# Two attention layers: weighted sums in four column quarters of TensorE, and the first projection summed over heads in PSUM

## The chip, the cores and the metric

The kernel runs on one core of a Trainium2 chip. The metric is the time of one execution on the device, in microseconds; the median of three runs is quoted, and one more execution was taken with the profiler.

## The reference

A batch of 32 sequences of 69 tokens (one class token, 36 image patches, 32 text tokens), 256 wide, goes through two transformer layers. What the change touches is the attention of both:

```
# layer 0: 16 heads of 16, causal; the projection WO is 16 x 256 and shared by the heads
A = softmax(where(causal, Q K^T / sqrt(16), -1e5))
Z = einsum('bhqk,bhkd->bhqd', A, V)
out = einsum('bhsd,de->bse', Z, WO) + 16 * bO
# layer 1: the same attention, then a full 256 x 256 projection
out = einsum('bhqk,bhkd->bhqd', weights, v).transpose(0, 2, 1, 3).reshape(B, T, D)
out = out @ c_proj_w + c_proj_b
```

Each attention's result is added to the residual. Layer 0 goes on with a routed feed-forward (8 experts, the best one per token), layer 1 with a quantized one that has a three-tap convolution between its two products.

## The kernel before

All engines run queues written out by hand, with semaphores between them. The work goes by pairs of sequences, 16 pairs, as a software pipeline: each engine's `body(s)` (layer 0) and `body1(s)` (layer 1) is one step, in which it does different stages of several pairs, `live(s, lag, PAIRS)` saying which. What stands first in `body` stands first in the engine's queue. PSUM banks a to h are shared by stages in a fixed cyclic order (`BANKS0`, `BANKS1`); `bank_is_free` and `bank_is_moved` turn that order into semaphore counts.

A pair has four units: two sequences times two halves of eight heads. Per unit TensorE makes the scores (`scores`, banks e and f by turns), VectorE takes the row maximum and subtracts it (`row_max`, `shift_scores`), ScalarE takes the exponential (`exp_scores`), TensorE turns the probabilities (`turn_p`, bank g) and ScalarE copies them to `pt` in two pieces (`move_pt_g`, `move_pt_h`); there are two `pt` buffers. Then `attend(p, u)` makes the weighted sums, one product per head: the turned probabilities of a head (69 x 69) are the stationary operand, and the head's values with a column of ones, and those of the next three heads as padding, are the 68 moving columns. Queries thus stand on partitions, and a head has 16 sums and one row sum beside each other. The first sequence's units go to bank d, the second's to bank h (its semaphore is called i).

VectorE then takes the reciprocal of the row sums (`row_sums`, 69 x 16) and multiplies (`norm_heads_summed` or `norm_heads`, 69 x 256). In layer 0 it sums over heads (`sum_heads`), TensorE turns the sums (`turn_sums`), ScalarE copies them (`move_ot`), and `project_sums` makes one product of 17 rows per sequence, the 17th being the bias. In layer 1 TensorE turns all heads (`turn_o`), ScalarE copies, and `project` makes two products per sequence.

Around this, in layer 0, ScalarE's step holds the norm of the tokens for the router (`norm2_routed`), which waits for GpSimd's `deviation2`, and the copy of the turned tokens (`move_x2`), for which TensorE's `logits` wait. GpSimd's step has the list writes (`list_tokens`, two indirect DMAs), two deviations and four query spreads (`spread_query`), each of which waits for the scores of an earlier unit.

Of the kernel before, what the change touches and what calls it, by code (L numbers as in the profile page):

```python
# [59 lines left out]
    a=[("rank", 6), ("turn_x2", 5), ("logits", 5), ("k", 3), ("turn_x", 2), ("turn_o", 4)],  # L60
# [10 lines left out]
    a=[("turn_x", 1), ("turn_o", 3), ("turn_x2", 4), ("k", 1)],  # L71
# [78 lines left out]
def program(nc, a, out):  # L150
    ctx = ExitStack()
    with ctx:
# [9 lines left out]
        heads_out = [banks["d"][0:T, :], banks["h"][0:T, :]]  # L162
# [26 lines left out]
        o_bias1 = sb("o_bias1", [T, D])  # L189
        wr = sb("wr", [128, KC, E])  # L190
# [20 lines left out]
        values_t = sb("values", [T, (2 * H + AHEAD) * (DH + 1)])  # L211
        vv = values_t[:, 0:2 * H * (DH + 1)].rearrange("t (b h d) -> t b h d", b=2, h=H)
# [8 lines left out]
        rden = sb("rden", [T, 2, H])  # L221
        on = sb("on", [T, 2, D])
        zs = sb("zs", [T, 2, DH + 1])
# [127 lines left out]
        bias_added = sem("bias_added")  # L351
        v_rows_made = sem("v_rows_made")
# [27 lines left out]
        def _(sp):  # L380
# [22 lines left out]
            sp.wait_ge(clears_done, 6)  # L403
            sp.dma_start(wo0[0:DH, :], a["wo0"]).then_inc(attn0_w_in, 16)
            sp.dma_start(wo0[DH:DH + 1, :], a["bo0"].unsqueeze(0)).then_inc(attn0_w_in, 16)
# [84 lines left out]
        def _(pool):  # L490
            S = LS[0]
            nc.gpsimd.memset(values_t[:, :], 1.0).then_inc(clears_done, 1)
            nc.gpsimd.memset(xt[:, :, :, T:TP], 0.0).then_inc(clears_done, 1)
            nc.gpsimd.memset(zs[:, :, DH:DH + 1], float(H)).then_inc(clears_done, 1)
            nc.gpsimd.memset(seen[:, :], 0.0).then_inc(clears_done, 1)
            nc.gpsimd.memset(ot[:, 0, :, :], 0.0).then_inc(clears_done, 1)
            nc.gpsimd.memset(wo0[:], 0.0).then_inc(clears_done, 1)
# [41 lines left out]

            def list_tokens(p):  # L540
# [9 lines left out]
            def body(s):  # L550
                if live(s, 6, PAIRS):
                    list_tokens(s - 6)
# [82 lines left out]
        def _(act):  # L635
            S, BK, order = LS[0], BS[0], BANKS0
            act.wait_ge(clears_done, 6)
            act.activation(table_probe[:], zs[0:1, 0, DH:DH + 1], ACT.Exp).then_inc(table_loaded, 1)
# [40 lines left out]
            def move_ot(S, BK, p, L):  # L679
                act.wait_ge(S["o_turned"], p + 1)  # L680
                wait(act, S["projected"], p)
                if L == 0:
                    act.activation(ot[0:DH + 1, 0, :, 0:T],
                                   banks["a"][0:DH + 1, 0:2 * T].rearrange("p (b t) -> p b t", b=2),
                                   ACT.Copy).then_inc(BK["a"], 1)
                else:
                    act.activation(ot[:, :, :, 0:T],
                                   banks["a"][:, 0:4 * T].rearrange("p (c b t) -> p c b t", c=KC, b=2),
                                   ACT.Copy).then_inc(BK["a"], 1)

# [20 lines left out]
            def move_v(S, BK, p):  # L711
                act.wait_ge(S["v_made"], p + 1)
                wait(act, S["attended"], UNITS * p)
                act.activation(vv[:, :, :, 0:DH], banks["b"][0:T, :].rearrange("t (b h d) -> t b h d", b=2, h=H),
                               ACT.Copy).then_inc(BK["b"], 1)
# [33 lines left out]
            def body(s):  # L749
# [30 lines left out]
                if live(s, 4, PAIRS):  # L780
                    move_ot(S, BK, s - 4, 0)
# [128 lines left out]
            def body1(s):  # L910
# [9 lines left out]
                if live(s, 3, PAIRS):  # L920
                    move_ot(S, BK, s - 3, 1)
# [49 lines left out]
        def _(dve):  # L971
# [51 lines left out]
            heads = [heads_out[b][:, 0:H * (DH + 1)].rearrange("t (h d) -> t h d", h=H) for b in range(2)]  # L1023

            def row_sums(p, b):
# [39 lines left out]
            def move_v(p):  # L1065
                dve.wait_ge(S["v_made"], p + 1)
                wait(dve, S["attended"], UNITS * p)
                if p == 0:
                    dve.wait_ge(attn0_w_in, 16 * 8)
                    dve.wait_ge(clears_done, 6)  # L1070
# [1002 lines left out]
```

## Time and profile before

| | |
|---|---|
| median of three runs | 820.64 us (819.37, 820.64, 826.07) |
| the profiled execution | 822.62 us, its span 820.8 us |
| busy share of the span | TensorE 92%, VectorE 71%, ScalarE 56%, GpSimd 47% |
| mean granted TensorE clock | 0.958 of full |

The span goes from the first to the last instruction. The shares are means over stages with different limits: an embedding and attention stage of layer 0 to about 305 us, the experts to about 430, and layer 1 to the end. In the tables below a product of f32 operands shows as two passes, each with its own load of the stationary operand, and a pass's duration includes what is pipelined, so that the distance between starts, not the duration, is what a pass costs in a row of them.

### The profile page before, as it was taken

The numbers are of one execution on the slowest core, as the hardware profiler recorded it, in microseconds if no ns is written. First come the engines' busy times: TensorE is split into PE (matmuls) and PEld (weight loads), VectorE is DVE, ScalarE is ACT, GpSimd is POOL, SyncE is SP. The second block draws the span as 40 slices with busy tenths as digits, with TensorE's granted clock in tenths as the row PEclk, the third lists the DMA queues.
The fourth block names the chain that finished last, engine by engine and source line by source line (L and its number), as shares of the span: only waits on it lengthen the run. The fifth ranks groups of instructions, "written<-read, shape, count | busy, mean of one in ns | idle before, by whom it ended". The sixth has DMA issues, their size and how long they took to land.

```text
span 820.8 us, 20814 instructions
## 1 busy us (share of the span) xinstructions
PE 754.1 (92%) x7213; PEld 696.5 (85%) x7213; DVE 583.4 (71%) x1452; ACT 460.8 (56%) x1064; POOL 383.6 (47%) x521
## 2 busy tenths in 40 slices
PE   4999999999999968799998999999999999999666
PEld 3999999999999957699998888888888888888555
DVE  1467777777777753144321358899999999999885
ACT  1455555555555532122221567788888888887572
POOL 1434555545556442222214677566666666653100
PEclk9999999999999977899999899999999999999788
DMA  6325321100000301677730000000000000000000
GB/s 179 102 66 205 69 60 16 27 8 9 9 9 16 98 10 38 200 208 212 218 92 21 8 15 11 8 16 15 15 16 16 15 15 16 15 10 8 8 15 14
DMA packets 27444, 43.27 MB, mean 53 GB/s; under 512 B 10553, under 2 KB 21726, under 8 KB 26830
## 3 DMA queue, kind: packets, MB, share of 16 engines
q1 hardware_dynamic: 17933, 33.03, 14.2%
q0 software_dynamic: 5808, 5.63, 3.1%
q10 hardware_dynamic: 3600, 3.28, 1.2%
q8 instruction: 60, 0.98, 0.6%
q14 instruction: 43, 0.34, 0.2%
HBM read 34.04 MB, written 7.88 MB: 51 GB/s over the span
## 4 chain that ended last, share of the span: by engine, by line
PE 59%; DVE 22%; issue 10%; DMA 5%; ACT 2%; POOL 1%; SPq 1%; DVEq 0%; ACTq 0%; POOLq 0%
PE bank_h L1642 6%; PE bank_d L1642 5%; PE bank_f L1618 4%; PE bank_e L1618 4%; PE bank_b L1605 4%; PE bank_a L1594 4%; PE bank_e L1799 3%; PE bank_g L1627 3%; PE bank_c L1653 3%; PE bank_c L1811 3%; PE bank_f L1799 3%; PE bank_d L1811 3%; PE bank_c L1594 3%; DVE diff L990 2%; DVE w L1309 2%
## 5 line engine op out<-in xcount | busy, mean ns | idle before, releaser
L510 POOL TENSOR_TENSOR qbd<-qt,consts_f 128x560 f32<-128x560 f32 x128 | 163.2, 1280 | 171.3 <-PE bank_e L1618 90.4
L657 ACT ACTIVATE prob<-diff 112x345 f32<-112x345 f32 x128 | 62.4, 488 | 33.1 <-DVE diff L990 32.9
L1642 PE MATMUL bank_h<-values,pt 69*69 69x68 f32 x1024 | 76.5, 230 | 3.0 <-ACT pt L674 2.7
L1642 PEld LDWEIGHTS bank_h<-values,pt 69*69 69x69 f32 x1024 | 71.9, 146 | 4.0 <-ACT pt L663 3.4
L1618 PEld LDWEIGHTS bank_e<-kt,qbd 128*112 128x112 f32 x640 | 72.2, 180 | 1.2
L1642 PEld LDWEIGHTS bank_d<-values,pt 69*69 69x69 f32 x1024 | 70.5, 143 | 2.2
L1618 PEld LDWEIGHTS bank_f<-kt,qbd 128*112 128x112 f32 x640 | 72.3, 180 | 0.0
L1618 PE MATMUL bank_e<-kt,qbd 128*112 128x69 f32 x640 | 71.9, 260 | 0.0
L1618 PE MATMUL bank_f<-kt,qbd 128*112 128x69 f32 x640 | 71.9, 260 | 0.0
L1642 PE MATMUL bank_d<-values,pt 69*69 69x68 f32 x1024 | 71.8, 226 | 0.0
L663 ACT ACTIVATE pt<-bank_g 69x336 f32<-69x336 f32 x128 | 57.3, 448 | 21.3 <-PE bank_g L1627 18.8
L1605 PE MATMUL bank_b<-wqkv,xt 128*69 128x256 f32 x256 | 60.8, 381 | 0.0
L518 POOL TENSOR_TENSOR veps<-mv,consts_f 69x2 f32<-69x2 f32 x64 | 12.4, 193 | 103.7 <-DVE mv L1012 60.4
L1627 PE MATMUL bank_g<-consts_f,prob 112*128 112x112 f32 (+1 forms) x384 | 59.6, 264 | 0.3 <-issue 0.3
L574 POOL DMA_INDIRECT diff<-expert_rows,tile_tokens x25 | 23.9, 955 | 76.5 <-PE bank_a L1790 65.2
L674 ACT ACTIVATE pt<-bank_g 32x224 f32<-32x224 f32 x128 | 45.4, 355 | 22.6 <-PE bank_g L1627 18.9
L834 ACT ACTIVATE w<-w,conv 128x138 f32<-128x138 f32 x128 | 55.9, 503 | 2.5 <-DVE w L1259 2.4
L982 DVE TENSOR_REDUCE rowmax<-bank_e 112x5 f32<-112x345 f32 x64 | 32.7, 511 | 28.2 <-PE bank_e L1618 28.0
L723 ACT ACTIVATE xn<-h,shift,rstd 69x256 f32<-69x256 f32 x64 | 34.6, 589 | 23.2 <-POOL shift L525 23.2
L1605 PEld LDWEIGHTS bank_b<-wqkv,xt 128*69 128x69 f32 x256 | 34.3, 141 | 15.6
L592 POOL DMA_INDIRECT base<-expert_results,yrow_i x32 | 40.7, 1272 | 9.8 <-issue 3.7
L522 POOL TENSOR_TENSOR rstd<-veps,consts_f 69x2 f32<-69x2 f32 x64 | 45.0, 703 | 0.0
(220 smaller groups left out, 1884.0 us busy)
## 6 DMA issues: line engine op xcount, KB each, us to landing
w<-in_w SPq DMA_DIRECT2D x25, 512.0 KB, 3.9
w<-in_w SPq DMA_DIRECT2D x1, 4096.0 KB, 14.1
patches<-in_patches SPq DMA_DIRECT2D x16, 222.0 KB, 2.6
expert_results<-prob ACTq DMA_DIRECT2D x25, 128.0 KB
expert_rows<-x SPq DMA_DIRECT2D x16, 138.0 KB
out<-h SPq DMA_DIRECT2D x15, 138.0 KB
f_raw<-in_f SPq DMA_DIRECT2D x2, 1024.0 KB, 8.1
wqkv<-in_wqkv SPq DMA_DIRECT2D x2, 768.0 KB
```

The costliest lines, as they stand in the source:

```text
L510: pool.tensor_tensor(qbd[u % 2][:], q.broadcast_to([128, NG, HPB, QG]), head_mask.unsqueeze(1).unsqueeze(3).broadcast_to([128, NG, HPB, QG ...
L657: act.activation(prob[u % 2][:], diff[u % 2][:], ACT.Exp, scale=DH ** -0.5).then_inc(S["prob_made"], 1)
L663: act.activation(pt[u % 2][:, :, 2:NG, :].rearrange("t h g q -> t g h q"), banks["g"][0:T, 0:3 * SR].rearrange("t (g h q) -> t g h q", g=3 ...
L674: act.activation(pt[u % 2][0:32, :, 0:2, :].rearrange("t h g q -> t g h q"), banks["g"][GS:128, SR:3 * SR].rearrange("t (g h q) -> t g h q ...
L834: act.activation(chunk(yc, j), chunk(hs, j), ACT.Identity, bias=conv[:, 3, j:j + 1], scale=conv[:, 1, j:j + 1]).then_inc(F["conv_mid"], 1)
L1594: ins = mm(banks[bank][:, m * 2 * TP:(m + 1) * 2 * TP], wqkv[:, c, kind * D + m * 128:kind * D + (m + 1) * 128], xt[:, c, :, :].rearrange( ...
L1605: ins = mm(banks["b"][0:T, b * D:(b + 1) * D], xt[:, c, b, 0:T], wqkv[:, c, 2 * D:3 * D], start=c == 0, stop=c == KC - 1)
L1618: ins = mm(sc[:, at, :], qbd[u % 2][:, g, :, :].rearrange("p h q -> p (h q)"), kt[:, m, b, 0:T], start=False, stop=at == NG - 1)
L1627: ins = nc.tensor.transpose(banks["g"][0:n, at * SR:(at + 1) * SR], prob_t[u % 2][0:SR, first:first + n], ident[0:SR, 0:SR])
L1642: ins = mm(heads_out[b][:, hd * (DH + 1):(hd + 1 + AHEAD) * (DH + 1)], pt[u % 2][:, i, :, :].rearrange("k g q -> k (g q)")[:, 0:T], values ...
L1799: ins = mm(banks["ef"[k]][:, j * 128:(j + 1) * 128], w1[:, t % W1_SLOTS, c, j * 128:(j + 1) * 128], xgt[k][:, c * 128:(c + 1) * 128], star ...
L1811: ins = mm(banks["cd"[k]][:, 0:D], ht[k][:, c * 128:(c + 1) * 128], w2[:, bass.ds(e, 1), c, :].rearrange("p e n -> p (e n)"), start=c == 0 ...
```

## The change

In both layers `attend` swaps the operands: the values of a head become the stationary operand, 32 columns wide (16 of values, 16 of zeros, by the parity of the head), and the turned probabilities move, 69 columns. Four pairs of heads go to four column quarters of TensorE, partitions 32j of the output; the two heads of a pair accumulate, each filling its half. A second set of products with a constant of ones in place of values gives the row sums, repeated over the 16 partitions of a head. A unit is 16 products of 32 columns in place of 8. The result stands with heads and their dimension on partitions, as the projection wants it, so the turns (`turn_o`, `turn_sums`) and ScalarE's copy (`move_ot`) go, and VectorE writes `ot` itself. The reciprocal is taken of 128 x (2 x 69), the product is 128 x (2 x 69).

Layer 0's projection has the weight repeated for the eight heads of a half and sums over heads in PSUM, two products per sequence; its bias is scaled once and added to the residual by GpSimd (`add_bias0`), and VectorE's sum of the projection waits for that. The order of units changes in both layers: 0 and 1 follow each other, and 2 and 3.

```
 def attend(p, u):
-    b, half = u // 2, u % 2
+    b, m = u // 2, u % 2
...
-    for i in range(HPB):
-        hd = half * HPB + i
-        first = (b * H + hd) * (DH + 1)
-        ins = mm(heads_out[b][:, hd * (DH + 1):(hd + 1 + AHEAD) * (DH + 1)],
-                 pt[u % 2][:, i, :, :].rearrange("k g q -> k (g q)")[:, 0:T],
-                 values_t[:, first:first + (1 + AHEAD) * (DH + 1)], start=True, stop=True)
+    for n in range(2):
+        for k in range(2):
+            for j in range(4):
+                of_head = v_halves[:, b * H + m * HPB + 2 * j + k].rearrange("t h d -> t (h d)")
+                of_one = cf[0:T, CF.at("one_halves")][:, k * 2 * DH:(k + 1) * 2 * DH]
+                ins = mm(units_out[b][32 * j:32 * j + 32, m, n, 0:T], of_one if n else of_head,
+                         pt[u % 2][:, 2 * j + k, :, :].rearrange("k g q -> k (g q)")[:, 0:T],
+                         start=k == 0, stop=k == 1)
...
+def norm_heads(p, b):
+    dve.wait_ge(S["rden_made"], 2 * p + b + 1)
+    wait(dve, S["projected"], p)
+    dve.tensor_tensor(ot[:, :, b, 0:T], units_out[b][:, :, 0, 0:T], rden1[:, b, :, 0:T],
+                      ALU.mult).then_inc(BK["di"[b]], 1)
+def unit_sums(p, b):
     dve.wait_ge(S["attended"], UNITS * p + 2 * b + 2)
-    dve.reciprocal(rden[:, b, :], heads[b][:, :, DH]).then_inc(S["rden_made"], 1)
+    dve.reciprocal(rden1[:, b, :, 0:T], units_out[b][:, :, 1, 0:T]).then_inc(S["rden_made"], 1)
...
 def project_sums(p):
-    bank_is_moved("a", "turn_o", p)
+    bank_is_moved("d", "attend0", p)
+    bank_is_moved("i", "attend1", p)
     for b in range(2):
-        ins = mm(banks["b"][0:T, b * D:(b + 1) * D], ot[:, 0, b, 0:T], wo0[:], start=True, stop=True)
+        for c in range(KC):
+            ins = mm(banks["b"][0:T, b * D:(b + 1) * D], ot[:, c, b, 0:T], wo0[:], start=c == 0, stop=c == KC - 1)
...
+def add_bias0(p):
+    if p == 0:
+        pool.wait_ge(bias0_scaled, 1)
+    pool.wait_ge(S["x_made"], 2 * p + 2)
+    hp = h[:, 2 * p:2 * p + 2, :]
+    pool.tensor_tensor(hp, hp, o_bias0[:].unsqueeze(1).broadcast_to([T, 2, D]), ALU.add).then_inc(bias0_added, 1)
...
 def add_projected_heads(p):
     dve.wait_ge(S["projected"], p + 1)
+    dve.wait_ge(bias0_added, p + 1)
...
-def sum_heads(p, b):
-    dve.wait_ge(BK["di"[b]], p + 1)
-    wait(dve, S["o_turned"], p)
-    dve.tensor_reduce(zs[:, b, 0:DH], on[:, b, :].rearrange("t (h d) -> t d h", h=H),
-                      X, ALU.add).then_inc(S["o_made"], 1)
```

Three places of the order. First TensorE in a steady step of layer 0, from the second unit's surroundings on (bank_d and bank_h are the units' sums, bank_g the turned probabilities, L1559 the turn of x2, L1714 the logits, L1605 the values); before:

```order
L1627 MATMUL bank_g<-consts_f,prob 69x112
L1627 MATMUL bank_g<-consts_f,prob 128x112 x2
L1642 MATMUL bank_d<-values,pt 69x68 x8
L1559 MATMUL bank_a<-consts_f,x 128x69 x4
L1642 MATMUL bank_h<-values,pt 69x68 x8
L1714 MATMUL bank_a<-wr,x2t 69x8 x4
L1627 MATMUL bank_g<-consts_f,prob 69x112
L1627 MATMUL bank_g<-consts_f,prob 128x112 x2
L1605 MATMUL bank_b<-wqkv,xt 69x256 x4
```

The same place now (the lines are those of the changed kernel: L1625 the units, L1608 the turned probabilities, L1540 the turn of x2, L1691 the logits, L1586 the values):

```order
L1625 MATMUL bank_d<-pt,v_halves 32x69 x8
L1625 MATMUL bank_d<-pt,consts_f 32x69 x8
L1608 MATMUL bank_g<-consts_f,prob 69x112
L1608 MATMUL bank_g<-consts_f,prob 128x112 x2
L1540 MATMUL bank_a<-consts_f,x 128x69 x4
L1691 MATMUL bank_a<-wr,x2t 69x8 x4
L1608 MATMUL bank_g<-consts_f,prob 69x112
L1608 MATMUL bank_g<-consts_f,prob 128x112 x2
L1586 MATMUL bank_b<-wqkv,xt 69x256 x4
```

The turn of unit 2's probabilities has moved behind the second unit, and the third unit, which stood between the turn of x2 and the logits, has gone to the end of the keys, ahead of the fourth.

Then GpSimd in the same step, from the last query spreads to the first deviation (qbd is the spread queries, veps, shift and rstd the deviation's values); before:

```order
L510 TENSOR_TENSOR qbd<-qt,consts_f 128x560 x4
L546 DMA expert_lists<-token_no,slot_i 18560x1 x2
L518 TENSOR_TENSOR veps<-mv,consts_f 69x2
L519 TENSOR_TENSOR shift<-mv,consts_f 69x2
L522 TENSOR_TENSOR rstd<-veps,consts_f 69x2
```

and now, with L546 the new sum and L554 the list writes:

```order
L510 TENSOR_TENSOR qbd<-qt,consts_f 128x560 x4
L546 TENSOR_TENSOR h<-h,o_bias 69x512
L554 DMA expert_lists<-token_no,slot_i 18560x1 x2
L518 TENSOR_TENSOR veps<-mv,consts_f 69x2
L519 TENSOR_TENSOR shift<-mv,consts_f 69x2
L522 TENSOR_TENSOR rstd<-veps,consts_f 69x2
```

The sum of bias and residual stands between the spreads and the list writes, ahead of the deviation.

Last TensorE at the turn of a step of layer 1 (L1618 the scores, L1642 the fourth unit); before:

```order
L1605 MATMUL bank_b<-wqkv,xt 69x256 x4
L1615 MATMUL bank_e<-consts_bf 112x5x69
L1618 MATMUL bank_e<-kt,qbd 112x69 x5
L1642 MATMUL bank_h<-values,pt 69x68 x8
L1615 MATMUL bank_f<-consts_bf 112x5x69
```

and now (L1625 are the third and the fourth unit):

```order
L1586 MATMUL bank_b<-wqkv,xt 69x256 x4
L1596 MATMUL bank_e<-consts_bf 112x5x69
L1599 MATMUL bank_e<-kt,qbd 112x69 x5
L1625 MATMUL bank_h<-pt,v_halves 32x69 x8
L1625 MATMUL bank_h<-pt,consts_f 32x69 x8
L1625 MATMUL bank_h<-pt,v_halves 32x69 x8
L1625 MATMUL bank_h<-pt,consts_f 32x69 x8
L1596 MATMUL bank_f<-consts_bf 112x5x69
```

The third unit has come here from the middle of the step, so that both units of the second sequence stand together.

## Rows read from the trace of the kernel before

**Rows 1.** Three stretches: from:to, length, busy us of each engine, clock, DMA.

```profile
155.95:173.47 17.52, 17.52 (x189) 16.61 (x190) 13.25 (x39) 9.47 (x25) 9.29 (x15) 1.00 0.07 15
475.00:491.00 16.00, 15.92 (x163) 14.20 (x162) 10.01 (x29) 10.41 (x27) 11.75 (x16) 1.00 0.05 12
604.87:625.37 20.50, 19.69 (x205) 17.95 (x204) 20.35 (x49) 17.17 (x39) 13.28 (x16) 1.00 0.06 17
```

**Rows 2.** The chain of waits: start, length, what; first and last of two recurring pieces.

```profile
56.17 1.73 PE bank_b L1605 x8
...
231.45 1.73 PE bank_b L1605 x8
...
522.87 1.28 DVE w L1276
...
748.36 1.28 DVE w L1276
```

**Rows 3.** TensorE in order of time, layer 0: start, busy us, line, passes.

```profile
156.84 1.16 PE L1642 MATMUL bank_d<-values,pt 69*69 69x68 f32 x16
...
159.13 0.41 PE L1559 MATMUL bank_a<-consts_f,x 69*128 69x69 f32 x4
159.38 1.16 PE L1642 MATMUL bank_h<-values,pt 69*69 69x68 f32 x16
160.38 0.61 PE L1714 MATMUL bank_a<-wr,x2t 128*69 128x8 f32 x8
...
168.85 0.28 PE L1677 MATMUL bank_a<-consts_f,zs 69*17 69x69 f32 x2
...
170.15 1.03 PE L1685 MATMUL bank_b<-wo,ot 128*69 128x256 f32 x4
171.02 0.45 PE L1627 MATMUL bank_g<-consts_f,prob 112*69 112x112 f32 x3
```

**Rows 4.** TensorE in order of time at the idle products near the end.

```profile
803.80 1.06 PE L1546 MATMUL bank_g<-consts_f 128*128 128x128 f32 x8
...
804.58 0.28 PE L1546 MATMUL bank_g<-consts_f 128*128 128x128 f32 x1
804.79 0.57 PE L1552 MATMUL bank_g<-consts_f 69*32 69x69 f32 x24
```

**Rows 5.** ScalarE in order of time in the same step of layer 0.

```profile
157.11 1.09 ACT L723 ACTIVATE x<-h,shift,rstd 69x256 f32<-69x256 f32 x2
158.33 0.45 ACT L663 ACTIVATE pt<-bank_g 69x336 f32<-69x336 f32 x1
158.81 0.36 ACT L674 ACTIVATE pt<-bank_g 32x224 f32<-32x224 f32 x1
159.58 0.40 ACT L745 ACTIVATE x2t<-bank_a 128x276 f32<-128x276 f32 x1 [0.42 <-PE bank_a L1559]
```

**Rows 6.** GpSimd in order of time there, and a group of layer 1's like sum.

```profile
169.17 1.14 POOL L510 TENSOR_TENSOR qbd<-qt,consts_f 128x560 f32<-128x560 f32 x1 [0.21 <-PE bank_f L1618]
...
174.32 0.19 POOL L525 TENSOR_TENSOR shift<-shift,rstd 69x2 f32<-69x2 f32 x1
...
L609 POOL TENSOR_TENSOR h<-h,o_bias 69x512 f32<-69x512 f32 x16 | 20.3, 1270 | 0.0
```

**Rows 7.** Groups on VectorE by shape: count, busy us, mean ns of one, idle before.

```profile
L1435 DVE RECIPROCAL qs<-am 69x2 f32<-69x2 f32 x16 | 2.4, 151 | 0.0
L1028 DVE RECIPROCAL rden<-bank_d 69x16 f32<-69x16 f32 x32 | 8.0, 249 | 9.3 <-PE bank_d L1642 8.9
L1213 DVE RECIPROCAL gate<-gate 69x32 f32<-69x32 f32 x1 | 0.3, 349 | 0.0
L1379 DVE TENSOR_TENSOR on<-bank_h,rden 69x256 f32<-69x256 f32 x16 | 6.6, 410 | 0.1
L995 DVE TENSOR_TENSOR v_rows<-v_bias,consts_f 128x138 f32<-128x138 f32 x1 | 0.3, 288 | 0.0
```

**Rows 8.** The page's bytes moved, GB/s in 40 slices of the span.

```profile
GB/s 179 102 66 205 69 60 16 27 8 9 9 9 16 98 10 38 200 208 212 218 92 21 8 15 11 8 16 15 15 16 16 15 15 16 15 10 8 8 15 14
```

More of the change, by code:

```diff
@@ L59 @@
 BANKS0 = dict(
-    a=[("rank", 6), ("turn_x2", 5), ("logits", 5), ("k", 3), ("turn_x", 2), ("turn_o", 4)],
+    a=[("rank", 6), ("turn_x2", 5), ("logits", 5), ("k", 3), ("turn_x", 2)],
     b=[("turn_e", 2), ("v", 3), ("project", 4)],
@@ L161, in program @@
         spread_cols = [banks["d"][:, 0:2 * T], banks["d"][:, 2 * T:4 * T]]
-        heads_out = [banks["d"][0:T, :], banks["h"][0:T, :]]
+        units_out = [banks[k][:, 0:4 * TP].rearrange("p (m n t) -> p m n t", m=2, n=2) for k in "dh"]
         rows = nc.dram_tensor("expert_rows", (ROWS + 1, D), F32, kind="Internal").ap()
@@ L351, in program @@
         bias_added = sem("bias_added")
+        bias0_scaled = sem("bias0_scaled")
+        bias0_added = sem("bias0_added")
         v_rows_made = sem("v_rows_made")
@@ L550, in body @@
             def body(s):
+                if live(s, 3, PAIRS):
+                    add_bias0(s - 3)
                 if live(s, 6, PAIRS):
@@ L1069, in move_v @@
                     dve.wait_ge(attn0_w_in, 16 * 8)
-                    dve.wait_ge(clears_done, 6)
-                dve.tensor_tensor(
-                    vv[:, :, :, 0:DH], banks["b"][0:T, :].rearrange("t (b h d) -> t b h d", b=2, h=H),
-                    v_bias[:].rearrange("t (h d) -> t h d", h=H).unsqueeze(1).broadcast_to([T, 2, H, DH]),
-                    ALU.add).then_inc(BK["b"], 1)
+                    dve.wait_ge(clears_done, 3)
+                    dve.tensor_scalar(o_bias0[:], o_bias0[:], float(H), None, ALU.mult).then_inc(bias0_scaled, 1)
+                for b in range(2):
+                    ins = dve.tensor_tensor(
+                        v_by_parity_out[:, b * HPB:(b + 1) * HPB],
+                        banks["b"][0:T, b * D:(b + 1) * D].rearrange("t (n k d) -> t n k d", k=2, d=DH),
+                        v_bias[:].rearrange("t (n k d) -> t n k d", k=2, d=DH), ALU.add)
+                ins.then_inc(BK["b"], 1)
             scored = banks["a"][0:T, 0:2 * E].rearrange("t (b e) -> t b e", b=2)
@@ L1373, in stats1 @@
                 ins.then_inc(S["stats1_made"], 1)
-            def norm_heads(p, b):
-                wait(dve, S["o_turned"], p)
-                dve.wait_ge(S["rden_made"], 2 * p + b + 1)
-                dve.tensor_tensor(on[:, b, :].rearrange("t (h d) -> t h d", h=H), heads[b][:, :, 0:DH],
-                                  rden[:, b, :].unsqueeze(2).broadcast_to([T, H, DH]), ALU.mult).then_inc(BK["di"[b]], 1)
             def x_max(p):
@@ L1730, in body @@
                     attend(s - 4, 0)
+                    attend(s - 4, 1)
                     turn_p(s - 4, 2)
-                    attend(s - 4, 1)
                 if live(s, 5, PAIRS):
                     turn_x2(s - 5)
-                if live(s, 4, PAIRS):
-                    attend(s - 4, 2)
                 if live(s, 5, PAIRS):
@@ L1744, in body @@
                 if live(s, 4, PAIRS):
+                    attend(s - 4, 2)
                     attend(s - 4, 3)
@@ L1917, in body1 @@
                 if live(s, 3, PAIRS):
+                    attend(s - 3, 2)
                     attend(s - 3, 3)
@@ L1951, in body1 @@
                     hidden_group(s - 4, 0)
-                if live(s, 2, PAIRS):
-                    attend(s - 2, 2)
                 if live(s, 4, PAIRS):
```

90 lines of the change are left out of this document (26 added, 64 removed).

## The prediction

> **What bounds the kernel now.** I read the stretches first. One steady step of the first attention layer lasts 17.52 us and TensorE is busy for all of it, VectorE for 13.25; one steady step of the second lasts 20.50 us, VectorE is busy for 20.35 of it and TensorE for 19.69; an early step of the second layer (475 to 491) is still TensorE's, 15.92 of 16.00, with VectorE at 10.01 [rows 1]. So a saving on TensorE is worth most in layer one, little in layer two, and there every microsecond added to VectorE is paid. The chain of waits gives the counts: layer one's steps recur every 17.53 us from 56.17 to 231.45, ten of them, and three shorter ones follow; layer two's full steps recur every 20.50 us from 522.87 to 748.36, eleven of them [rows 2]. Then I read the order in time on TensorE, ScalarE and GpSimd around the weighted sums of layer one, to see who hands to whom.
>
> **TensorE's products.** An attend unit takes 1.00 us now, from 159.38 to 160.38, for 16 passes, as each f32 product is two passes; that is 62 ns a pass [rows 3]. Four units a step are 4.00 us. Afterwards a unit is 16 products, 32 passes, in four column quarters. The trace has such products, the idle ones of line 1552, of the same 69 x 32 by 69 shape: 24 passes are busy for 0.57 us; one pass lasts 1.16 - 15 x 0.062 = 0.22 by the unit above, so starts are (0.57 - 0.22) / 23 = 15 ns apart [rows 3, 4]. So four run side by side, and 32 passes take 0.48 us: 0.52 saved a unit, 2.08 a step.
>
> Going into quarters costs something: the last full product before them starts at 804.58, the first quarter product at 804.79, 0.21 later, where full ones follow each other by (1.06 - 0.28) / 7 = 0.11 [rows 4]. I take 0.10 us a switch, with 0 and 0.21 as ends, and two runs of units a step give four switches, 0.40 us. The Trainium skill (TensorEngine Tiling (Array Packing), Key Properties) says that changing the tiling mode drains the engine, a rule that speaks against quarters between full products. By that rule a switch costs at least what the gap shows, and at 0.21 a step would lose 0.44 more; the trace agrees in kind, with the 0.10 above.
>
> In layer one the two short transposes go (0.28 us together), and the projection doubles from two products to four: it took 0.87 us, 170.15 to 171.02, and will take 1.74 [rows 3]. TensorE's own sum falls by 2.08 - 0.40 + 0.28 - 0.87 = 1.09 us. In layer two the four turns of the heads go, 0.25 us by the like turn of x2 (159.13 to 159.38) [rows 3]: 2.08 - 0.40 + 0.25 = 1.93.
>
> **Layer one: what is late next.** The order changes with it. Before, the third unit stood between the turn of x2 and the router logits, and its 1.00 us covered ScalarE's copy of x2. Now nothing stands there. Walk from the start of the first unit, at 156.84, as zero. Before, the turn of x2 starts at 2.29, the logits at 3.54 [rows 3]; two units and a turn of probabilities fill the 2.29, so that turn takes 0.29. After: a switch, two units, a switch, the turn: 0.10 + 0.96 + 0.10 + 0.29 = 1.45, and the turn of x2 ends at 1.70. ScalarE starts its copy of the turned probabilities 0.20 after that turn ends, as before (158.33 against 158.13); then come the second copy and the copy of x2, 0.48, 0.36 and 0.40 [rows 5]: 1.65 + 1.24 = 2.89, so the logits at 2.90. TensorE stands idle from 1.70 to 2.90. The logits start 0.64 earlier than before, the unit moved behind them costs 0.96 + 0.20 in place of 1.00 for the two that remain, which takes back 0.16, and the projection less the transposes takes back 0.59: a step gets 0.1 us longer, not 1.09 shorter.
>
> GpSimd adds to it. Its new sum of residual and bias is 69 x 512, as the one of line 609, 1.27 us [rows 6]. It stands behind the fourth query spread and ahead of the two list writes and of the deviation that ScalarE's norm of x2 waits for. Before, that deviation is ready at 174.32 + 0.19 = 174.51, the norm starts at 157.11 + 17.52 = 174.63: no slack [rows 5, 6]. The chain starts with the spread (169.17), which waits for the scores of unit 1, and from those scores to the first unit TensorE now needs 0.59 more; so the deviation comes 1.27 - 0.59 = 0.7 us later against TensorE, and the norm, 1.09 long, runs from about 0.85 to 1.94. It stands ahead of the copies on ScalarE's queue, which could have begun at 1.65: another 0.30. The turn of x2 waits for the norm too, but ends under the copies. So +0.41 us a step, 13 steps: +5.3. The first step of units has no logits yet and keeps the 1.09. Layer one: +4.2. With switches at 0 a step is at +0.01, at 0.21 at +0.85: +0.1 to +11.1 for the 13.
>
> VectorE in layer one gets the two longer reciprocals below, at most 1.6 us, and a second short move of the values, and loses two reduces; its 13.25 of 17.52 hold that, under TensorE's step. Without that cover it would cost the same as in layer two. The copy of the heads that leaves ScalarE stood before the first exponential, off the path. The new wait of VectorE's projection sum for GpSimd is met a step ahead, since the bias sum of a pair runs before the pair's first unit; fewer clears at the start let SP and ScalarE pass earlier, ahead of the patches. These I cost at nothing.
>
> **Layer two: VectorE.** Its reciprocal now takes the row sums spread over 128 partitions, 138 elements in a row where it took 16. Rows of 2, 16 and 32 elements took 0.151, 0.249 and 0.349 us [rows 7], 6.6 ns an element, so 138 take 0.349 + 106 x 0.0066 = 1.05 us: 0.80 more. The ends by the two slopes between the rows are 1.01 and 1.09; the nearest row of 138 elements on VectorE, a product, took 0.288, but a product gains only about 1 ns an element, so I take the reciprocals' own slope. The product with the heads shrinks from 256 elements to 138, 0.41 to 0.29: 0.13 saved. Both come twice a step: 2 x (0.80 - 0.13) = +1.34 us on an engine with 0.15 idle. Behind the reciprocal of one image stand shift, maximum and the convolution's long sums, and TensorE waits for the shifts; it has 2 us of room now. Eleven steps: +14.7; the twelfth has one of the two: +0.7. In the three early steps TensorE saves up to 1.93, of which the longer reciprocal, ahead of the shift that frees a scores bank, takes its 0.80: -1.1 each, -3.4. Layer two: +12.0.
>
> The Trainium skill (VectorE: DVE Perf Modes, First, the fixed hardware budget) says that a reciprocal is an iterated divide with a repeat count of 8. Eight times the product's 1.1 ns is 9 ns an element, an estimate: 1.36 us each, and 845 in all; the rows say 6.6 and stand.
>
> **Start.** The projection's weights are loaded eightfold and the bias to 69 rows, with the constants some 0.21 MB more. I cost that at nothing, since the first products wait for patches that are issued ahead or after in small steps; at the 179 GB/s of the first slice it is 1.2 us where it is not hidden [rows 8].
>
> **Sum.** 4.2 + 12.0 = +16 on the profiled execution's 822.6 us: 839. That execution was 2.0 above the median of the three runs, 820.64, so 837.
>
> **Rivals.** *Layer one keeps its saving*: ScalarE's copy of x2 is done when TensorE comes to the logits. It decides at 1.2 us of ScalarE work and waiting after the turn of probabilities; against it stands the in-order queue with two copies ahead, for it only that durations are those of an engine that is 54% busy. Then each of the 13 steps is 1.09 shorter in place of 0.41 longer, 20 us: 817, not slower. *The reciprocal is cheap*: three short rows are a far reach to 138; at the product's 0.29 a full step of layer two loses 0.2 and an early one the whole 1.9, 8 in place of +12.0: 817. *Both*: 797. *Four unlike streams share worse than one*: the idle products all stream the same matrix, the heads do not. At 90 ns for four in place of 60 a unit is 0.72, a step of layer one 0.96 longer, layer two hides it: 850. *No side by side at all*: 32 passes at 60 ns are 1.92 us a unit, 3.7 us a step over before, and TensorE becomes the bound in layer two too: some 915. The row of 15 ns speaks against it.
>
> **How the numbers follow.** Chances: forecast 0.68, layer one keeps its saving 0.10, cheap reciprocal 0.06, both 0.03, worse sharing 0.09, none 0.04. The forecast alone spans 832 to 845 by the ends of the switches, the reciprocal and the start. The range 817 to 850 reaches to the two single rivals below and to the worse sharing above; with one of them left out on either side it would miss more than 2 in 10 or the bound of a cost. One per cent, 8 us, is about what a measurement of this kernel can tell from no change. Faster by more: 0.04, both rivals together. Within: 0.17, the two alone. Slower: 0.79, two in a hundred taken off for the edges of the cases.
>
> **What would show it.** Right: 128 x 138 reciprocals near 1.05 us; full steps of layer two near 21.8 us with VectorE busy throughout; quarter products starting every 15 ns; in layer one TensorE idle about 1.2 us before the logits, released by ScalarE's copy of x2, and GpSimd's sum between the spread and the list writes, steps near 18.0. Wrong: steps of layer one under 17 us, a reciprocal under 0.5 us, or a granted clock that falls in the steady steps, as TensorE now stands idle more; that last I have no price for here.

## The result, and the profile after

| | before | after |
|---|---|---|
| median of three runs, us | 820.64 | 867.63 (863.05 to 867.88) |
| ratio | | 1.0537 [1.0447, 1.0628] |
| profiled execution, its span | 822.6, 820.8 | 867.88, 866.0 |

The changed kernel is 47 us slower where 16 were forecast, and the time lies outside the range. Below, layers are counted from 0, as in the code and in the expectations: layer 0 is the prediction's layer one, layer 1 its layer two.

Stretches of the changed kernel first: two neighbouring steps of layer 0, from logits to logits, and one of layer 1. Columns as in [rows 1]; the last but two is the granted clock.

```profile
57.00:75.27 18.27, 17.22 (x255) 15.21 (x255) 13.49 (x37) 9.31 (x24) 7.86 (x14) 1.00 0.09 26
75.27:95.25 19.98, 18.99 (x255) 16.06 (x255) 13.59 (x38) 9.20 (x24) 10.67 (x16) 0.91 0.51 203
599.38:620.74 21.36, 18.32 (x262) 15.67 (x263) 21.33 (x50) 16.98 (x38) 13.32 (x16) 1.00 0.06 15
```

Where a step of layer 0 took 17.53 before [rows 2], there are two kinds now: 18.27 at the full clock (2.4 GHz), and some 19.95 in which the clock was at its lower level (1.2 GHz) for part of the time; such a stretch is called a fall below. In both TensorE is about 1 us short of busy. Layer 1's step went from 20.50 to 21.36, with VectorE busy for 21.33 of it.

TensorE in order of time, at the place of [rows 3]; the bracket is its idle time and what ended it:

```profile
72.22 0.45 PE L1625 MATMUL bank_d<-pt,v_halves 69*32 69x69 f32 x16
72.49 0.42 PE L1625 MATMUL bank_d<-pt,consts_f 69*32 69x69 f32 x16
...
73.33 0.51 PE L1608 MATMUL bank_g<-consts_f,prob 112*69 112x112 f32 x3
73.76 0.47 PE L1540 MATMUL bank_a<-consts_f,x 69*128 69x69 f32 x4
75.27 0.64 PE L1691 MATMUL bank_a<-wr,x2t 128*69 128x8 f32 x8 [1.05 <-ACT x2t L743]
75.76 0.55 PE L1608 MATMUL bank_g<-consts_f,prob 112*69 112x112 f32 x3
76.11 3.55 PE L1586 MATMUL bank_b<-wqkv,xt 128*69 128x256 f32 x8
```

Sixteen quarter passes take 0.24 to 0.27 us from start to start, 15 to 17 ns a pass. Then the logits wait 1.05 us for ScalarE's copy of x2, and just behind that wait the values take 3.55 us, twice their time of before (161.17 to 162.90, 1.73): the clock has fallen. The stretch of these values, and a whole later step with a fall:

```profile
76.10:79.50 3.40, 3.40 (x11) 2.00 (x10) 2.89 (x8) 0.80 (x2) 2.23 (x2) 0.51 0.89 368
211.95:231.90 19.95, 18.98 (x255) 16.13 (x255) 13.48 (x37) 9.31 (x24) 10.34 (x16) 0.91 0.05 8
```

In the first the granted clock is half of full; the values lose 1.7 us in it, which is what such a step is longer by. The second has the same fall at a DMA share of 0.05, so the transfers that fill the DMA engines in the step from 75.27 on (0.51) are not needed for it. ScalarE at that place, which answers to [rows 5]:

```profile
72.61 1.09 ACT L721 ACTIVATE x<-h,shift,rstd 69x256 f32<-69x256 f32 x2 [0.28 <-POOL shift L525]
73.87 0.45 ACT L673 ACTIVATE pt<-bank_g 69x336 f32<-69x336 f32 x1 [0.17 <-PE bank_g L1608]
74.34 0.35 ACT L684 ACTIVATE pt<-bank_g 32x224 f32<-32x224 f32 x1
74.72 0.40 ACT L743 ACTIVATE x2t<-bank_a 128x276 f32<-128x276 f32 x1
```

The copy of x2 (74.72) stands behind two copies of probabilities for a unit that TensorE's order puts after the keys. The waits of TensorE for that copy from 57 to 310 us (total, times, longest):

```profile
PE bank_a L1691 <- ACT x2t L743: 14.1, 13, 2.5
```

GpSimd, which answers to [rows 6], and VectorE's groups in layer 1, which answer to [rows 7]:

```profile
182.44 1.14 POOL L510 TENSOR_TENSOR qbd<-qt,consts_f 128x560 f32<-128x560 f32 x1 [0.21 <-PE bank_f L1599]
183.54 1.26 POOL L546 TENSOR_TENSOR h<-h,o_bias 69x512 f32<-69x512 f32 x1
185.00 1.24 POOL L554 DMA_INDIRECT expert_lists<-token_no,slot_i  x1 [0.20 <-issue]
...
188.82 0.19 POOL L525 TENSOR_TENSOR shift<-shift,rstd 69x2 f32<-69x2 f32 x1
```

```profile
L1027 DVE RECIPROCAL on<-bank_h 128x138 f32<-128x138 f32 x9 | 9.0, 1005 | 0.0
...
L1021 DVE TENSOR_TENSOR ot<-bank_h,on 128x138 f32<-128x138 f32 x9 | 2.6, 286 | 0.0
```

**Where the 45 us between the two spans lie.** By the starts of the logits in both traces: up to the first logits +1.8 (55.21, now 57.00). The next eleven steps +22.0 (192.8, now 214.8): 11 x 0.74 = 8.1 for the full-clock step, and eight of them, each with a fall, are longer by another 1.7, which is 13.6. The last four steps of layer 0 +7.3. From there to layer 1's first values +1.5. Layer 1 to the end +12.6 (374.9, now 387.5). Together 45.2.

### The profile page after: what moved, and what is told of

Same layout as the page of the kernel before. It is cut to its first block, busy times and chain, and to the rows that moved or that the text cites. A ratio compares the mean times of both kernels' runs of the same rounds, so it can differ in the third digit from the quotient of the medians.

```text
span 866.0 us, 24767 instructions
## 1 busy us (share of the span) xinstructions
PE 754.4 (87%) x9229; PEld 659.4 (76%) x9229; DVE 602.4 (70%) x1437; ACT 454.3 (52%) x1032; POOL 401.7 (46%) x534
## 3 DMA queue, kind: packets, MB, share of 16 engines
q1 hardware_dynamic: 18115, 33.25, 13.6%
## 4 chain that ended last, share of the span: by engine, by line
PE 49%; DVE 24%; issue 13%; DMA 4%; POOL 4%; ACT 4%; SPq 1%; DVEq 0%; another core or an unknown queue 0%; ACTq 0%; POOLq 0%
PE bank_b L1586 5%; PE bank_e L1599 4%; PE bank_f L1599 4%; PE bank_c L1636 3%; PE bank_e L1773 3%; PE bank_g L1608 3%; PE bank_f L1773 3%; PE bank_b L1662 3%; PE bank_c L1785 3%; PE bank_h L1625 3%; PE bank_d L1785 2%; PE bank_a L1575 2%; DVE w L1270 2%; PE bank_c L1575 2%; DVE rowmax L976 2%
## 5 line engine op out<-in xcount | busy, mean ns | idle before, releaser
L1586 PE MATMUL bank_b<-wqkv,xt 128*69 128x256 f32 x256 | 74.1, 441 | 2.8 <-DVE am L1406 2.8
L1599 PEld LDWEIGHTS bank_f<-kt,qbd 128*112 128x112 f32 x640 | 74.2, 184 | 0.0
L1599 PE MATMUL bank_f<-kt,qbd 128*112 128x69 f32 x640 | 73.7, 264 | 0.0
L1608 PE MATMUL bank_g<-consts_f,prob 112*128 112x112 f32 (+1 forms) x384 | 63.7, 277 | 2.3 <-ACT prob L667 2.3
L1586 PEld LDWEIGHTS bank_b<-wqkv,xt 128*69 128x69 f32 x256 | 40.2, 165 | 24.6 <-issue 13.9
L1027 DVE RECIPROCAL on<-bank_h 128x138 f32<-128x138 f32 x32 | 32.5, 1015 | 35.9 <-PE bank_h L1625 35.9
L1608 PEld LDWEIGHTS bank_g<-consts_f,prob 112*128 112x128 f32 (+1 forms) x384 | 42.3, 154 | 7.1 <-ACT prob L667 3.0
L1880 PE MATMUL bank_b<-f,w 128*69 128x256 bf16 x248 | 31.6, 283 | 18.4 <-DVE h L1330 18.2
L554 POOL DMA_INDIRECT expert_lists<-token_no,slot_i x32 | 38.4, 1200 | 12.5 <-issue 7.7
L721 ACT ACTIVATE x<-h,shift,rstd 69x256 f32<-69x256 f32 x64 | 34.9, 593 | 17.5 <-POOL shift L525 17.5
```

Source lines behind the costliest of these rows:

```text
L721: act.activation(dst[:, b, :], row_of(p, b), ACT.Identity, bias=shift[:, which, b:b + 1], scale=rstd[:, which, b:b + 1]).then_inc(S[("x_ma ...
L1586: ins = mm(banks["b"][0:T, b * D:(b + 1) * D], xt[:, c, b, 0:T], wqkv[:, c, 2 * D:3 * D], start=c == 0, stop=c == KC - 1)
L1599: ins = mm(sc[:, at, :], qbd[u % 2][:, g, :, :].rearrange("p h q -> p (h q)"), kt[:, m, b, 0:T], start=False, stop=at == NG - 1)
L1608: ins = nc.tensor.transpose(banks["g"][0:n, at * SR:(at + 1) * SR], prob_t[u % 2][0:SR, first:first + n], ident[0:SR, 0:SR])
```

## The experiments

Theory A: the moved third unit leaves TensorE idle ahead of the logits, and the granted clock answers to that idle time. Theory B: the light quarter products lower the clock by themselves. Theory C: GpSimd's sum is what lengthens the step. All times are medians; kernels are timed against runs of the kernel before on the same chip.

**Filling the wait.**

```diff
     turn_x2(s - 5)
+    fill(s - 3, 4)        # 4 products of ident into bank b
     logits(s - 5)
```

> The changed kernel with four idle products of the identity (128 columns each, about 0.21 us apiece at full clock) between the transposes of x2 and the logits of each middle step of layer 0, so that TensorE runs while ScalarE copies x2; their result is overwritten. No useful work is added or removed and the logits still wait for the same copy. Theory A (TensorE's idle microsecond ahead of the logits is what the granted clock answers to): layer 0 keeps the full clock, its steps are all 18.3 to 18.5 us instead of a mixture with 19.6 to 20.0, eight to ten such falls go, and the run is 12 to 20 us shorter, 848 to 856 us. Theory B (the quarter products lower the clock by themselves, whatever TensorE does beside them): the falls stay, 863 to 870 us. Theory C (GpSimd's sum is what lengthens the step): no change, 866 to 870 us.

847.93 us, 1.0303 [1.0280, 1.0326]: 20 us back for work that serves nothing. A step, and its TensorE rows:

```profile
208.49:226.76 18.27, 18.21 (x263) 16.10 (x263) 13.49 (x37) 9.32 (x24) 10.03 (x14) 1.00 0.04 7
```

```profile
225.68 1.11 PE L1615 MATMUL bank_b<-consts_f 128*128 128x128 f32 x8
226.76 0.64 PE L1696 MATMUL bank_a<-wr,x2t 128*69 128x8 f32 x8
```

Eight of eleven steps are now within 0.2 of 18.27, the full-clock step of the changed kernel; two long ones remain near 100 us, and one of 19.02 at the full clock. As A expects, against B.

**The same filling elsewhere.**

```diff
+    fill_elsewhere(s, 4)  # 4 products of ident into bank c
     embed(s)
```

> The changed kernel with the same four idle products (0.85 us a step) not in the wait ahead of the logits but behind the fourth unit, ahead of the patches' embedding: pure extra work, the wait stays at about 1 us. Theory A (the idle time at the logits is what the clock answers to, there and then): the falls stay, every step from the sixth on is about 0.85 us longer, 872 to 880 us. Theory B (TensorE's work over the whole step counts, wherever it stands): the falls go, steps of 19.1 us, 855 to 864 us.

876.22 us, 1.0691 [1.0636, 1.0746]. The wait stays, and ten of eleven steps have the longer time:

```profile
162.60:183.50 20.90, 19.91 (x263) 17.14 (x264) 13.62 (x38) 9.37 (x24) 10.58 (x16) 0.92 0.15 22
```

```profile
PE bank_a L1696 <- ACT x2t L743: 10.8, 11, 1.6
```

The same work helps ahead of the logits and harms behind the fourth unit, as A expects. What counts is that TensorE is busy at the place where it stood idle.

**The order alone, on the old units.** The kernel before, with

```diff
     attend(s - 4, 0)
-    turn_p(s - 4, 2)
     attend(s - 4, 1)
+    turn_p(s - 4, 2)
     turn_x2(s - 5)
-    attend(s - 4, 2)
     logits(s - 5)
...
     keys(s - 3)
+    attend(s - 4, 2)
     attend(s - 4, 3)
```

> The kernel before with the changed kernel's order in layer 0 and nothing else: third unit moved behind the keys beside the fourth, the third's transposes behind the second unit, units of 64 products of full width. In the changed kernel 1.51 us pass from the transposes of x2 to the logits, before 1.25 with the third unit between, so the order alone costs 1.51 - 1.25 + 1.00 = 1.26 us a step at full clock, 16 us in 13 steps. Theory A (TensorE's idle microsecond lowers the clock whatever the units are): falls of the clock come in too, about 1.6 us in more than half of the steps, 850 to 858 us. Theory B (it takes the light quarter products as well): the clock stays full in layer 0, 836 to 841 us. Theory D (the wait is a matter of the quarters, not of the order): 820 to 826 us.

856.40 us, 1.0462 [1.0400, 1.0524]. No quarter product runs here, and both kinds of steps are there:

```profile
138.10:157.00 18.90, 17.71 (x189) 16.70 (x189) 13.39 (x38) 9.48 (x25) 9.31 (x14) 1.00 0.13 9
157.00:177.60 20.60, 19.41 (x189) 17.76 (x189) 13.39 (x38) 9.50 (x25) 9.31 (x14) 0.92 0.08 21
```

```profile
156.99 0.64 PE L1714 MATMUL bank_a<-wr,x2t 128*69 128x8 f32 x8 [1.19 <-ACT x2t L745]
```

The full-clock step is 1.37 longer than before (1.26 expected) and a fall adds 1.7, as in the changed kernel; two early steps take 22.1. The time is A's. B falls as the cause here: the quarters are not needed for it. They even save: 18.27 against 18.90.

**GpSimd's sum later.**

```diff
-    add_bias0(s - 3)
     list_tokens(s - 6)
...
     spread_query(s - 2, 1)
+    add_bias0(s - 3)
     spread_query(s - 2, 2)
```

> The changed kernel with GpSimd's sum of the projection's bias moved from the head of its step to behind the second spreading of queries, so that the second layer norm's deviation no longer queues behind its 1.26 us. Theory A: the transposes of x2 start without a wait in the steady steps already, so the logits still wait about 1 us for ScalarE's copy and the clock still falls; the run gains 0 to 5 us, 862 to 868 us. Theory B: the same. Theory C (GpSimd's sum is the cause in layer 0): the step falls to about 17.5 us and the run to 845 to 852 us.

869.82 us, 1.0554 [1.0505, 1.0603]. Nothing gained; the one step at the full clock is the same:

```profile
157.56:175.82 18.26, 17.08 (x254) 15.20 (x255) 14.49 (x38) 9.25 (x24) 10.52 (x16) 1.00 0.10 24
```

C fails for this order. ScalarE's rows above say why: the norm that waits for GpSimd ends at 73.70, and the next copy waits for TensorE's turn of probabilities until 73.87 anyway.

**The order of before, with quarters.** The diff of the order alone, backwards, on the changed kernel.

> The changed kernel with TensorE's order of layer 0 as in the kernel before (first unit, transposes of the third, second unit, transposes of x2, third unit, logits, and the fourth unit behind the keys), the units still in quarters; two more changes in and out of the quarter mode a step, 0.4 us. Theory A: the third unit (0.5 us) covers half of the copy of x2, the wait at the logits falls from 1.0 to 0.3 to 0.5 us, most falls of the clock go, the step is 17.3 to 18.0 us, layer 0 is 15 to 25 us shorter and the run 842 to 853 us. Theory B (the quarters lower the clock): the falls stay and the run is 860 to 870 us. Theory C: the same 860 to 870 us.

858.42 us, 1.0482 [1.0407, 1.0558]: 9 us back, which is above A's range and 2 us short of the other. The third unit waits for ScalarE's copies of its own probabilities (the second ends at 167.89, the unit starts at 168.00), and falls come in about every second step. One gap and the values behind it:

```profile
168.00 0.45 PE L1625 MATMUL bank_h<-pt,v_halves 69*32 69x69 f32 x16 [0.29 <-issue]
...
169.60 3.43 PE L1586 MATMUL bank_b<-wqkv,xt 128*69 128x256 f32 x8
```

The gaps of the steps ahead of this one and behind it are as long (0.29 and 0.30) and no fall follows them, so the length of the gap alone does not decide.

**That order, with the late sum.** Both edits.

> The order of layer 0 as before, units in quarters, and GpSimd's sum behind the second spreading of queries. With the order of before alone the gap of 0.5 us stood between the transposes of x2 and the third unit, where ScalarE's moves of the third unit's transposes come behind its second norm, which had waited 0.42 us for GpSimd's deviation. Theory A with this reading (the sum matters here, and only here): the gap goes, the clock stays full, steps of 17.3 to 17.6 us, the run 828 to 838 us. Rival (the gap is made by the moves themselves, 0.8 us long, behind a unit of 0.5 us that covers less): 850 to 860 us, as without the late sum.

853.55 us, 1.0413 [1.0362, 1.0464]: the rival's time. Six steps keep a gap. Those without one are as A expected, 17.5 us and filled by TensorE, with the quarters at the full clock; behind this gap, inside the third unit and with no releaser in the trace, the clock falls:

```profile
167.40:184.90 17.50, 17.50 (x258) 15.32 (x255) 14.52 (x38) 9.29 (x24) 10.55 (x16) 1.00 0.08 14
```

```profile
130.02 0.49 PE L1626 MATMUL bank_h<-pt,consts_f 69*32 69x69 f32 x15 [0.41 <-issue]
130.73 0.64 PE L1692 MATMUL bank_a<-wr,x2t 128*69 128x8 f32 x8 [0.23 <-ACT x2t L744]
...
131.54 3.29 PE L1587 MATMUL bank_b<-wqkv,xt 128*69 128x256 f32 x8
```

**That order, with its gap filled.**

```diff
     turn_x2(s - 5)
+    fill(s - 3, 2)
     attend(s - 4, 2)
     logits(s - 5)
```

> The order of layer 0 as before, units in quarters, with two idle products (0.43 us) between the transposes of x2 and the third unit, where the profile of the run with the order of before shows a gap of about 0.5 us and the clock still falls in about every second step. Theory A (it is the idle time, however short, next to the quarters): the falls go, the steps are 17.7 to 17.9 us, the run 838 to 844 us. Theory B (the quarters and logits are light enough by themselves): falls stay, 852 to 860 us.

845.30 us, 1.0326 [1.0262, 1.0391], a little over A's upper end. In the profiled execution, the fastest of four at 840.26, every full step is like this one, apart from two long steps near 100 us:

```profile
167.80:185.70 17.90, 17.90 (x262) 15.70 (x258) 13.26 (x37) 9.14 (x24) 10.47 (x16) 1.00 0.07 14
```

**The copy covered by useful work.** TensorE, ScalarE, and the late sum:

```diff
     turn_p(s - 4, 2)
     turn_x2(s - 5)
+    values(s - 3, 0)      # first sequence of the pair
     logits(s - 5)
+    values(s - 3, 1)
     turn_p(s - 4, 3)
-    values(s - 3)
     keys(s - 3)
 # ScalarE
     norm2_routed(s - 5)
+    move_x2(s - 5)
     move_pt_g(s - 4, 2); move_pt_h(s - 4, 2)
-    move_x2(s - 5)
```

> The changed kernel with layer 0 rearranged so that something stands between the transposes of x2 and the logits: ScalarE copies x2 ahead of the third unit's transposes, TensorE computes the first half of the values (0.87 us) ahead of the logits and the second half behind them, and GpSimd's sum stands behind the second spreading. No work is added or left out, layer 1 is as in the changed kernel. Theory A: TensorE has no wait at the logits, the clock stays full in layer 0, the step is what TensorE's work takes, 18.27 less the wait of 0.9 to 1.0 us, 17.3 to 17.5 us; the run is layer 1's cost of 10 to 13 us above the kernel before, 828 to 834 us. Rival (light quarter products next to transposes and logits let the clock fall even without a wait): 845 to 858 us.

827.87 us, 1.0068 [1.0034, 1.0102], just under A's 828 to 834: 40 us of the 47 are gone, with no work added or left out. How much of it is the copy's new place and how much the half of the values is not separated.

**Layer 1 alone, and layer 0 alone.** The other layer as in the kernel before.

> Layer 0 as in the kernel before, layer 1 as in the changed kernel (quarters, reciprocals and products over the whole bank, no transposes of the heads): the layer 1 part by itself. From the two traces layer 1 is 12.6 us longer (steady step 21.36 after 20.50), so 833 to 836 us if the layers add up; 822 to 826 us if the longer layer 1 of the changed kernel came from layer 0's state (clock) and not from its own work.

> Layer 0 as in the changed kernel, layer 1 as in the kernel before: layer 0's part of the change by itself. Theory A: the two layers add up, so with 10 to 13 us for layer 1 alone out of 45, layer 0 alone costs 30 to 36 us: 850 to 858 us. Rival (the two layers' losses overlap): under 845 us.

830.93 us, 1.0135 [1.0086, 1.0185], 2 us below its range, and 851.45 us, 1.0397 [1.0362, 1.0433], as theory A expects: by the ratios +11 and +33 us, which add up to the 44 of the changed kernel's ratio. In layer 1 alone the step is the changed kernel's:

```profile
605.20:626.57 21.37, 18.32 (x262) 15.68 (x263) 21.34 (x49) 17.02 (x38) 13.02 (x16) 1.00 0.06 16
```

**A copy in place of layer 1's reciprocal.**

```diff
-    dve.reciprocal(rden1[:, b, :, 0:T], units_out[b][:, :, 1, 0:T])
+    dve.tensor_copy(rden1[:, b, :, 0:T], units_out[b][:, :, 1, 0:T])
```

> The changed kernel with the reciprocal of the denominators in layer 1 replaced by a plain copy of the same 128x138 elements from the same bank to the same tile: layer 1's normalisation of the heads is left out, layer 0 is untouched. Theory A for layer 1 (VectorE is its bound, and the two reciprocals of 1.00 us are the added cost): a copy costs 0.25 to 0.35 us, VectorE's work falls by 1.3 to 1.5 us a step, the step goes from 21.36 to 20.0 to 20.6 us, where TensorE's queue may take over, and the run is 8 to 15 us shorter, 853 to 860 us. Rival for layer 1 (the quarter products' place in TensorE's queue sets the step, not VectorE): less than 3 us, 865 to 868 us.

847.54 us, 1.0295 [1.0270, 1.0321]: 20 us less, more than the 8 to 15 expected. From layer 1's first values to the end it is 368.4 us against 387.5 and 374.9 before; the eleven full steps give 12 of these 19, the four early ones 2.7, the end 4.5. Its full step and the copy:

```profile
599.24:619.52 20.28, 18.18 (x262) 15.70 (x263) 20.24 (x49) 16.94 (x38) 13.54 (x17) 1.00 0.06 16
```

```profile
L1030 DVE COPY on<-bank_h 128x138 f32<-128x138 f32 x10 | 2.9, 286 | 0.0
```

The copy is 0.72 shorter, twice a step, and the step falls by 1.08 to 20.28, below the 20.50 of before: VectorE is the bound, TensorE (18.18) is not, and without the longer reciprocals nothing of layer 1's loss is left.

**The inverse on GpSimd.** ScalarE copies, and

```diff
+    d = rden1[:, b, :, 0:T]
+    pool.tensor_tensor(d, d, minus_one, ALU.pow)
```

> Layer 0 as in the kernel before, layer 1 in quarters, but VectorE's reciprocal is taken off it: ScalarE copies the 128x138 denominators out of the bank and GpSimd raises them to the power -1 in place; VectorE is left with the product of 0.29 us. The price of the power over 138 elements is open: 69x2 take 0.70 us here, a sum over 69x2 0.19 us, a sum over 69x512 1.26 us. If it is mostly a fixed price (0.5 us and 2.5 ns an element, 0.9 us): VectorE's step falls from 21.36 by 2.0 us, ScalarE's rises by 0.6 to 17.6, the step is 19.4 to 20.3 us, 808 to 820 us. If it goes by elements (0.51 us for two, 35 us for 138): GpSimd sets a step of 60 us and more, above 1200 us.

1512.32 us, 1.8456 [1.8391, 1.8521]; the second case, at a lower price than it gave:

```profile
L621 POOL TENSOR_TENSOR on<-on,consts_f 128x138 f32<-128x138 f32 x23 | 519.5, 22587 | 33.2 <-ACT on L927 33.2
```

22.6 us for 138 elements in each of 128 rows, 0.16 us an element of a row, where VectorE's reciprocal takes 7 ns.

**Layer 0 covered, layer 1 as before; then with the early sum.**

> Layer 0 as in the run with the copy of x2 covered (quarters, second half of the values behind the logits, late sum), layer 1 as in the kernel before. Theory A: layer 0's step stays at 16.9 us after 17.53 in the kernel before, 8 us in 13 steps, less 1 us at the start, and layer 1 costs what it did: 809 to 816 us, faster than both kernels. Rival (the full clock in layer 0 hung on something in layer 1's program, or the shorter step is given back in the experts' part, which waits for the expert weights): 818 to 823 us.

> The same with GpSimd's sum where the changed kernel has it, ahead of its list writes and of the second norm's deviation. Theory A: here the second norm is close to the critical path, so the sum's 1.26 us shows as 0.2 to 0.7 us of wait at the transposes of x2 a step, and the clock falls again in part of the steps: 815 to 840 us. Rival (GpSimd's sum costs nothing anywhere): the same time as with the late sum, 809 to 816 us.

818.42 us, 0.9986 [0.9962, 1.0009], and 818.48 us, 0.9979 [0.9956, 1.0002]: no difference from the kernel before that the runs can tell, nor between the two. The first is above A's 809 to 816. The traces tell the steps apart, late sum first:

```profile
179.80:196.70 16.90, 16.90 (x255) 14.97 (x254) 12.64 (x39) 9.17 (x24) 10.41 (x15) 1.00 0.07 12
```

```profile
142.60:159.80 17.20, 17.14 (x255) 15.11 (x255) 12.63 (x38) 9.31 (x24) 10.52 (x16) 1.00 0.19 26
```

TensorE with the late sum, the piece that answers to [rows 3]:

```profile
178.32 0.51 PE L1640 MATMUL bank_g<-consts_f,prob 112*69 112x112 f32 x3
178.66 0.41 PE L1571 MATMUL bank_a<-consts_f,x 69*128 69x69 f32 x4
178.91 1.03 PE L1617 MATMUL bank_b<-wqkv,xt 128*69 128x256 f32 x4
179.78 0.61 PE L1732 MATMUL bank_a<-wr,x2t 128*69 128x8 f32 x8
```

In these steps no wait is left, and they take 16.9, 0.6 under the kernel before. With the early sum the turn of x2 comes 0.23 later and the step is 17.2, but no full step shows a fall. Layer 0 as a whole gains nothing in the profiled execution: from the first logits to the last it takes 254.4 us, as before (55.20 to 309.61; 55.21 to 309.56). Seven steps give 4.2 us, and two long ones near 100 us, 20.54 and 18.61, take 4.1 back. The first of them holds a wait of 3.5 us at the logits, as ScalarE stands idle ahead of the copy:

```profile
92.14 0.40 ACT L758 ACTIVATE x2t<-bank_a 128x276 f32<-128x276 f32 x1 [4.51 <-remote]
```

The trace names no engine and no transfer as the releaser. In the second the granted clock is 0.91. So the shorter step is shown, and a shorter run is not; the profiled span's 4 us (816.6 against 820.8) lie behind layer 0's last logits, and runs differ by more (815 to 823).

## Why the prediction was wrong, step by step

**The step that failed** is layer 0's "+0.41 us a step, 13 steps: +5.3". That sum presupposes the full clock, and the clock did not stay full; the prediction named the case ("a granted clock that falls in the steady steps") and said "that last I have no price for here". It had foreseen the idle time of 1.2 us (1.05 measured) and its place and releaser, but priced it as lost time only. The price is in the trace: 1.7 us a fall, in eight of eleven steps, because the values behind the wait run at half clock (76.10 to 79.50). So a step costs 0.74 at the full clock and some 2.4 with a fall. Three runs carry it: filling the wait removes most falls, the same filling elsewhere does not, and the order alone brings them in with the old units. The Trainium skill (TensorE: Matmul & The Clock Gate, A second HAM failure mode: psum-queue depth-cycling) describes short idle times between groups of products after which the clock swings to and fro between its two levels; the trace agrees, with waits of 0.3 to 1.2 us.

**The full-clock step** is 0.74 longer in place of 0.41. The prediction counted thirteen steps; from logits to logits the traces have fifteen, eleven of them full.

- *The walk to the logits* is 3.15 us (from 72.12, a switch of 0.10 ahead of 72.22, to 75.27) where the prediction had 2.90 without GpSimd: +0.25. The copies start 0.10 later than it had them, and the logits start 0.15 after the last copy ends (74.72 + 0.40), where it had 0.01.
- *GpSimd's 0.30* is not in it. The sum lies where it was put, but the late norm still ends before the copies can begin. With the copy covered the sum does cost 0.3 (17.20 against 16.90), at the turn of x2.
- *The fourth unit* with its switches took back 0.26 (keys and two units: 59.54 to 63.31, 3.77 with the embedding; before 3.51), not 0.16.
- *The two short transposes* freed nothing. Their 0.28 was a duration; by starts they took 0.16 (168.85 to 169.01), and they stood inside a wait of the third scores for VectorE's shift of the first ones. These scores start 0.16 after that shift ends, before and after.

So 0.10 + 0.25 + 0.10 + 0.28 = 0.73. Before:

```profile
167.76 0.32 PE L1615 MATMUL bank_f<-consts_bf 128*112 128x345 bf16 x1
...
169.01 0.36 PE L1615 MATMUL bank_e<-consts_bf 128*112 128x345 bf16 x1
```

```profile
168.33 0.52 DVE L990 TENSOR_TENSOR diff<-bank_e,rowmax 112x345 f32<-112x345 f32 x1
```

After:

```profile
64.66 0.31 PE L1596 MATMUL bank_f<-consts_bf 128*112 128x345 bf16 x1
...
65.91 0.36 PE L1596 MATMUL bank_e<-consts_bf 128*112 128x345 bf16 x1
```

```profile
65.23 0.52 DVE L984 TENSOR_TENSOR diff<-bank_e,rowmax 112x345 f32<-112x345 f32 x1
```

**TensorE's own sum**, -1.09, is -0.62 where it can be seen, in the covered step (16.91 after 17.53). Units -2.02 (two take 0.99), projection +0.86 and transposes 0 leave 0.54 for the switches, where 0.40 was taken and 0.84 was the end. The quarter passes came as read from the idle products, so *no sharing* and *worse sharing* are out. The Trainium skill's rule of the drained engine (TensorEngine Tiling (Array Packing), Key Properties) agrees in kind: about 0.14 a switch here by this subtraction, less than the 0.21 it was given.

**The start**, costed at nothing, is +1.8 up to the first logits. The covered run loads the same weights and has its first logits at 55.20, as before (55.21), so the loads cost nothing, as forecast; the 1.8 goes with the order.

**Layer 1** was right in its bound, and its sum, +12.0 forecast and +12.6 in the trace, came out near by luck, as two of its terms missed in opposite directions. The reciprocal takes 1.005 us (1.05 forecast) and the product 0.286 (0.29). But a full step grew by 0.86, not 1.34, and eleven of them give +9.0, not +14.7. The measured durations give 2 x (0.756 - 0.124) = 1.26; VectorE's busy time grew by 0.98 (20.35 to 21.33) and its idle time fell by 0.12. The other 0.28 these rows, whose neighbours overlap, do not place. The four early steps took 3.9 more (78.0 us after 74.1) where they were to give 3.4 back. The first two are 2.4 shorter, as the prediction has it; then the clock falls here too. The third step, before and after:

```profile
480.93:498.75 17.82, 17.22 (x184) 15.55 (x183) 10.79 (x32) 12.52 (x32) 13.57 (x19) 1.00 0.04 11
```

```profile
511.12:534.19 23.07, 20.30 (x245) 17.98 (x244) 12.53 (x35) 11.98 (x30) 14.30 (x22) 0.78 0.03 8
```

What brings this fall no run here tests; with layer 1 alone the four early steps take 74.6. The Trainium skill's repeat count of 8 (VectorE: DVE Perf Modes, First, the fixed hardware budget) would have been 1.36 us by the estimate from the product; the measured 1.005 decides.

**The rivals**: layer 0 did not keep its saving, since the two copies ahead of x2 held it back; the cheap reciprocal is out. No rival ended near 868, and the range had no room for a fall of the clock, though the forecast itself put an idle microsecond into each step.

## What to carry to other kernels

When a shorter product is moved out of a place where it covered another engine's copy, price the hole twice: the idle time, and the clock that may fall behind it. Put useful work into the hole first (here half of the values, and the urgent copy ahead of two that can wait), and only then count what the shorter products save. A saving beside a wait that stands anyway, like the two transposes here, is nothing.

## What was not expected of the hardware

- Gaps of 0.3 to 0.6 us beside quarter products were followed by a fall of the granted clock in part of the steps, and 0.43 us of idle products there kept it full in every full step of the profiled execution but the two near 100 us.
- GpSimd's power over 128x138 elements takes 22.6 us, and its sum over 69x512 takes 1.26.
- What stays open: why a fall comes behind one wait and not behind another of the same length (three of eleven steps of the changed kernel are at 18.3 us), and why two steps near 100 us, close to where the DMA share is 0.51, stay long in runs whose wait is filled, while the kernel before takes 17.53 there at a DMA share of 0.69.
